# When VectorE and TensorE load the schedule words of the cell passes: three groups at a round's top, or one group inside the group before it

### What does this kernel compute?

```python
def _sage_layer(h, src, dst, W_self, W_neigh, b, n_nodes):
    msg = h[src]
    agg = jax.ops.segment_sum(msg, dst, num_segments=n_nodes)
    ...
    return h @ W_self + (agg / jnp.maximum(deg, 1.0)) @ W_neigh + b
...
h = _sage_layer(x, src, dst, W_self1, W_neigh1, b1, n)
h = _sage_layer(h, src, dst, W_self2, W_neigh2, b2, n)
...
msg = norm[:, None] * h[row]                                  # GCN layer
agg = jax.ops.segment_sum(msg, col, num_segments=N)
```

### Which lines change?

Each engine now keeps one set of five registers. In the middle of a group's body it loads five words: the four of the next group and `low` of the one behind it. At the top of the next body these are copied to registers of their own, so that the set is free for the next load. On VectorE the load stands between the build for the next group and the wait for `s_sum`; on TensorE behind the first visit's segment of the sixth portion (`c` = 5), before the gather of the last one. The load at a round's top and the one for the last group are gone; the prologue loads five words on each engine, and VectorE one word ahead of them.

```diff
-            def schedule(eng, it, n):
-
-                regs = [eng.alloc_register(f"cell_word_{nc.next_id()}") for _ in range(n * SCHED)]
-                eng.load(regs, sched[0:1, bass.ds(it * (CELL_STEP * SCHED), n * SCHED)])
-                return [ranged(eng, regs[k:k + SCHED]) for k in range(0, n * SCHED, SCHED)]
...
             def over_rounds(eng, body):
 
                 rounds = CELLS // CELL_STEP
-                of = schedule(eng, 0, 1)
-                body(-1, CELL_STEP - 1, [None] * CELL_STEP + of)
+                regs = [eng.alloc_register(f"cell_word_{nc.next_id()}") for _ in range(SCHED + 1)]
+
+                def words():
+
+                    low, end, more, pairs = ranged(eng, regs[0:SCHED], False)
+                    return low, end, more, pairs, eng.snap(regs[SCHED], min_val=0, max_val=WINDOWS - 1)
+
+                def following(it, r):
+                    def load():
+                        eng.load(regs, sched[0:1, bass.ds(it * (CELL_STEP * SCHED) + (r + 1) * SCHED, SCHED + 1)])
+                    return load
+
+                eng.load(regs[SCHED:SCHED + 1], sched[0:1, 0:1])
+                body(-1, CELL_STEP - 1, [None] * SCHED + [eng.snap(regs[SCHED], min_val=0, max_val=WINDOWS - 1)],
+                     following(-1, CELL_STEP - 1))
                 with nc.Fori(0, rounds, engines=[eng.engine], hint_back_edge=True) as it:
-                    of = schedule(eng, it, CELL_STEP + 1)
                     for r in range(CELL_STEP):
-                        body(it, r, of)
-                of = schedule(eng, rounds, CELLS - rounds * CELL_STEP)
+                        body(it, r, words(), following(it, r))
                 for r in range(CELLS - rounds * CELL_STEP):
-                    body(rounds, r, of)
+                    body(rounds, r, words(), following(rounds, r))
...
                         if there(it, r, 1):
                             k = (r + 1) % 2
-                            low1 = of[r + 1][0]
                             build(k, g0 + (r + 1), low1, s_place, g0 * 2 + (2 * r + 4), s_hot)
+                            following()
...
+                            if c == n_pick - 2 and there(it, r, 1):
+                                following()
```

More of the change, by code:

```diff
@@ L1164, in cell_pass, with ranged @@
             n_pick = -(-SLOT_TILES // PICK)
-            def schedule(eng, it, n):
-                regs = [eng.alloc_register(f"cell_word_{nc.next_id()}") for _ in range(n * SCHED)]
-                eng.load(regs, sched[0:1, bass.ds(it * (CELL_STEP * SCHED), n * SCHED)])
-                return [ranged(eng, regs[k:k + SCHED]) for k in range(0, n * SCHED, SCHED)]
-            def ranged(eng, regs):
+            def ranged(eng, regs, donate=True):
                 most = CELLS * (WINDOWS + 1)
[L1175 to L1178, removed]
+                return (eng.snap(regs[0], donate=donate, min_val=0, max_val=WINDOWS - 1),
+                        eng.snap(regs[1], donate=donate, min_val=1, max_val=WINDOWS),
+                        eng.snap(regs[2], donate=donate, min_val=1 - WINDOWS, max_val=most),
+                        eng.snap(regs[3], donate=donate, min_val=1 - WINDOWS, max_val=most))
@@ L1295, in add_up, with body @@
                         add_visit(w).then_inc(s_add, 1)
-                    def body(it, r, of):
+                    def body(it, r, words, following):
                         g0 = it * CELL_STEP
                         g = g0 + r
+                        low, end, more, pairs, low1 = words
                         if there(it, r, 0):
-                            low, end, more, pairs = of[r]
                             with dve.If(low + 2 < end):
@@ L1343, in gather, with body @@
                         last.then_inc(s_gathered, 1)
-                    def body(it, r, of):
+                    def body(it, r, words, following):
                         g0 = it * CELL_STEP
                         k = r % 2
+                        low, end, more, pairs, _ = words
                         for c in range(n_pick):
```

### What does the profiler show before the change?

One profiled execution on the slowest core, in us unless ns is written; L12 is line 12 of the kernel. 1 busy time (PEld: TensorE's weight loads), 2 busy tenths in 40 slices (PEclk: granted clock), 3 DMA queues, 4 the chain that ended last, 5 costly groups with the idle time before them and its releaser, 6 DMA issues. The chain is left out here.

```text
span 8952.5 us, 265733 instructions
## 1 busy us (share of the span) xinstructions
PE 4891.5 (55%) x94327; PEld 3979.6 (44%) x94328; DVE 5244.9 (59%) x16996; ACT 1976.7 (22%) x3084; POOL 3365.2 (38%) x3400
## 2 busy tenths in 40 slices
PE   1222222224444454444466667588776877768775
PEld 1222222222344444444455555455555555545554
DVE  4434433435544554454577777667775677666776
ACT  1111111112211111111100000254323532235322
POOL 5777777772477777777500000010000000000000
PEclk8555555556666666666677777699987999869998
DMA  3222222220233333333222222211101110011101
GB/s 86 59 57 60 59 59 58 60 58 19 79 89 89 89 92 89 89 89 89 59 65 79 81 77 85 94 50 38 28 23 50 46 34 28 30 66 46 34 28 42
DMA packets 277911, 548.41 MB, mean 61 GB/s; under 512 B 81684, under 2 KB 106900, under 8 KB 274825
## 3 DMA queue, kind: packets, MB, share of 16 engines
q1 hardware_dynamic: 143124, 411.34, 14.8%
q0 software_dynamic: 107552, 114.03, 6.6%
q10 hardware_dynamic: 26656, 16.06, 0.6%
HBM read 468.81 MB, written 72.33 MB: 60 GB/s over the span
## 5 line engine op out<-in xcount | busy, mean ns | idle before, releaser
L554 POOL DMA_INDIRECT store<-table,store x3136 | 3141.3, 1002 | 1038.4 <-issue 955.1
L707 PE MATMUL ps_all<-store 128*128 128x65 bf16 (+1 forms) x18816 | 991.3, 232 | 1709.7 <-DVE store L626 1550.2
L1204 PE MATMUL ps_all<-store 128*128 128x192 bf16 x13416 | 1564.1, 261 | 514.2 <-DVEq L1294 280.9
L707 PEld LDWEIGHTS ps_all<-store 128*128 128x128 bf16 x18816 | 944.5, 124 | 1760.8 <-issue 1760.8
L1285 DVE TENSOR_SCALAR store<-lanes,turned 128x256 bf16<-128x256 bf16 x8346 | 1669.7, 280 | 50.4 <-DVE turned L1281 42.3
L1204 PEld LDWEIGHTS ps_all<-store 128*128 128x128 bf16 x13416 | 1120.8, 102 | 866.1 <-issue 826.5
L1260 ACT CAST store<-ps_all 128x768 bf16<-128x768 f32 x1350 | 1076.3, 798 | 1747.6 <-PE ps_all L1339 1701.4
L1232 POOL DMA_INDIRECT store<-table_b,spill_row x225 | 216.1, 960 | 2442.4 <-PE ps_all L1339 2287.2
L729 PE MATMUL ps_all<-wide,store 128*128 x9408 | 508.7, 235 | 813.5 <-DVE store L642 813.5
L729 PEld LDWEIGHTS ps_all<-wide,store 128*128 128x128 bf16 x9408 | 478.3, 126 | 839.1 <-issue 838.6
L682 DVE TENSOR_TENSOR store<-store 128x512 f32<-128x512 f32 x196 | 135.6, 692 | 1101.2 <-DMA store<-table,store 1101.2
(11 more groups left out here) (228 smaller groups left out, 5459.3 us busy)
## 6 DMA issues: line engine op xcount, KB each, us to landing
store<-in_dst_rows SPq DMA_DIRECT2D x196, 512.0 KB
store<-lows_d SPq DMA_DIRECT2D x75, 784.0 KB, 5.2
store<-in_edge_attr SPq DMA_DIRECT2D x196, 256.0 KB, 2.6
store<-table,store POOLq DMA_INDIRECT x3136, 2.5
store<-cells_d SPq DMA_DIRECT2D x114, 392.0 KB, 3.0
turned<-cells_d SPq DMA_DIRECT2D x111, 392.0 KB
cells_d<-store SPq DMA_DIRECT2D x75, 392.0 KB, 5.7
wide<-attr_d SPq DMA_DIRECT2D x588, 48.0 KB
```

What stands on the lines that cost most here:

```text
L554: nc.gpsimd.indirect_dma_start(rows_f[:, g % SLOTS, j, :], None, table, bass.IndirectOffsetOnAxis(ap=src[:, g * TILES + j:g * TILES + j + ...
L707: last = nc.tensor.matmul(ps_pair[r % 2][:, b * width:(b + 1) * width], onehot[r % 2][b][:, j, :], value[r][:, j, i, 0:width], start=(b == ...
L1204: last = nc.tensor.matmul(to, hot[:, q, half * P:(half + 1) * P], rows[:, q, :] if q < SLOT_TILES else spill, start=(q == 0), stop=True, s ...
```

### How fast was the old version?

| | us |
|---|---|
| median of 3 runs | 8932.15 |
| lowest and highest of them | 8915.97, 8933.47 |
| the profiled execution, its own time | 8954.18 |
| its span, first to last instruction | 8952.5 |
| the three cell passes in it, from the first to the last instruction on VectorE, about | 5777 to 6747, 6832 to 7804, 7934 to 8910 |

### Faster or slower?

The edit saved 0.63% of the run time.

| | before | changed |
|---|---|---|
| median, us (6 runs each) | 8931.18 | 8870.76 |
| lowest and highest | 8915.97, 8934.38 | 8854.37, 8890.65 |
| ratio, 95% interval | | 0.9937 [0.9926, 0.9948] |
| profiled execution | 8954.18 | 8871.53 |
| its span | 8952.5 | 8869.8 |

The account below looks back on a forecast made before the run. VectorE was taken to set the pace in later rounds, both engines in the first stretch; 26 × 0.80 = 20.8, plus 6.0 and 0.35, is 27.2 us a pass, 82 over three: 8932.15 − 82 = 8850 us, range 8820 to 8885.

Parts of the forecast that it names:

- TensorE becomes the bound: Light rounds: TensorE's mid-body load fully exposed, gaining 0.4 us or nothing; 55 us in all, 8877; chance 0.16.
- Load hidden on VectorE: Middle of VectorE's group: the five-word load costs nothing, covered by the build's queue with some 1.9 us remaining.
- the slower rival: Middle of VectorE's group: a load waits until the queue is empty; 133 us more, 9065; chance 0.05.
- 0.80 us per round at VectorE's tops: VectorE's round tops: load and two register instructions removed, register copies added; net gain 0.80 us, bounds 0.7 to 0.95.
- A load of five words takes 0.417 us: Mid-group loads: 0.417 us for five words, estimated by a line through four words (0.354) and twelve (0.854).
- 0.3 us exposed per group on TensorE: TensorE, ahead of the last portion's gather: 0.3 us of each five-word load exposed, bounds 0 and 0.54.
- I take 0.55 for the first 11 rounds: First 11 rounds of a pass: gain of 0.55 us a round, between VectorE's 0.80 and TensorE's 0.25; 6.0 us.
- TensorE's gain of 0.25: TensorE's light round: 0.85 us removed and 0.6 added, from 18.22 to 17.97 us.
- More than the sum: First stretch: less TensorE idle time at the tops lifts the granted clock; about 100 us, 8832; chance 0.09.
- Time outside the three passes moves: Outside the cell passes: a change in time there was named as a sign that the prediction is wrong.

Follow-up runs that it names:

- VectorE's part alone: VectorE loads in the middle of a group as in the change, TensorE at a round's top as before; 8867.85 us against 8933.25 before, ratio 0.993.
- TensorE's part alone: TensorE loads in the middle of a group as in the change, VectorE at a round's top as before; 8949.53 us against 8933.25 before, ratio 1.0021.
- the added ones: Twelve more loads of various sizes and start words, on both engines ahead of every pass of the changed kernel; its passes took 2833 us.

### Why was the prediction right or wrong?

The direction was right, and 8870.76 lies inside the range of 8820 to 8885 but outside the forecast's own of 8835 to 8865. That it lies inside is in part luck: the passes gained 43 us, which taken from 8931.18 gives 8888; for the rest no cause is known, and unchanged code scatters by more. What came is nearer to the first rival, "TensorE becomes the bound", with its 55 us and 8877: nothing in the first 11 rounds, the full gain in the last 20. By its steps:

- **"Load hidden on VectorE": right.** L1216 follows the build at 5981.82 without idle time, although the load was 0.18 us longer than forecast. With that the slower rival, that a load waits until the queue is empty, falls. VectorE's part alone, with two such loads in every round, gained 60 us in the passes.
- **"0.80 us per round at VectorE's tops": somewhat too large, 0.66.** In light rounds the idle time at the top went from 2.236, 2.260 and 2.248 us in the three passes to 1.380, 1.423 and 1.477 (medians), a gain of 0.86 to 0.77, and the second group lost 0.11 for the copy (0.117 had been taken) and 0.22 more in the first pass. The last 20 rounds gained 0.66 each (39.8 / 60), 8 us less in all than at 0.80.
- **"A load of five words takes 0.417 us": wrong, 0.598.** A straight line through four and twelve words can't be drawn where the cost has steps: by the fit above four words are one read, five and eight two, twelve three. The Trainium skill, in the section of the page "DMA: Bandwidth & Descriptors" on latency and other measured facts, has about 600 ns as the floor of such a load; that figure happens to be right for five words, and is no floor, since one word took 0.33 us and four 0.37. (What the page has on spreading the cost is that the compiler unrolls four times; on the number of words in a load it says nothing.)
- **"0.3 us exposed per group on TensorE": the step that failed, 0.50.** I took it that the array's queued matmuls would cover part of the load. The gap that the timeline shows is indeed 0.29, but the last portion's gather and its segment, now 0.39 us apart (5979.41 to 5979.80) and 0.23 where the load stands elsewhere, come later by the rest. The four matmuls of that portion are too short to rebuild the lead. In the round that I had priced, one of two groups with two visits each, this size alone did no harm: there VectorE stayed the bound.
- **"I take 0.55 for the first 11 rounds": wrong, −0.05.** It rested on the failed step and on that round, which doesn't stand for them: 42 of their 66 groups have one visit. VectorE was already waiting for sums there, 16.4 us in the first stretch, and I read that as a part of the rounds in which TensorE's gain of 0.25 would count. There two loads of 0.50 and a copy outweigh the 0.85 at the top. TensorE's part alone lost 0.53 us in each of these 33 rounds, and VectorE's alone gained 0.38. This term and the next 6 rounds (4.8 us instead of 14) make up 29 of the missing 39 us.
- **"More than the sum"**, by a higher clock, did not come: over the same groups of a pass the granted clock moved by at most 0.02, up or down.
- **"Time outside the three passes moves": it did, by some 40 us between the two profiled executions, and meant nothing.** It was a bad sign to name, since that time scatters by about as much in runs of one kernel.

### What carries over to other kernels?

A load of schedule words into registers belongs where its sequencer has queued work ahead of it *and* enough behind it to get its lead back before the next wait; three portions earlier, the same load cost 32 us less here. Judge such a change engine by engine, and look at how long each handed-over result lies before it is read, in every kind of group and not in one round taken for all: where it is waited for already, each added tenth counts. Load words in aligned groups of four (measured on these two engines, from the SBUF), and where code that you haven't touched scatters by 50 us, measure between two markers around the code that you have.

### What was not expected of the hardware?

- The price of a load follows reads, not words: 0.33 us for one word, 0.37 for four aligned, 0.75 for three, 0.97 for four shifted by one.
- VectorE's first loads of the third pass are stretched, in every profile: 1.667 us before, 1.587 after; of the added ones up to 2.787 us. TensorE's own weren't (at most 0.88 us before, 0.62 after), but the ones added to it were, up to 2.99 us. Why wasn't tried.
- In the first pass alone the idle time between two groups grew by 0.22 us beyond the copy, the same in two executions of the change: time in which its sequencer carries out nothing, on either side of one branch. What it waits for is open as well.
